# Expert round: order of the next round's ranks, one-hots, gathers and transposes

**Profile.** The page is one execution under the profiler, slowest core; times in us unless marked ns, Lnnn a source line. Parts: engine busy times, 40 slices in busy tenths (PEclk is TensorE's granted clock), DMA queues, the critical chain, the costliest instruction groups (busy, mean ns, idle before and its releaser), DMA issues.

```text
span 422.1 us, 9858 instructions
## 1 busy us (share of the span) xinstructions
PE 384.6 (91%) x3387; PEld 325.6 (77%) x3387; DVE 301.0 (71%) x899; ACT 256.6 (61%) x765; POOL 142.9 (34%) x236
## 2 busy tenths in 40 slices
PE   1969999998999789999999999999999898997897
PEld 1557889898789778888888888888888775677586
DVE  2447356677375487888888888888887787679573
ACT  1644655632656586786768767787768766770413
POOL 3293201167362212224553255433432125211200
PEclk9966999999999999999999999999999999999999
DMA  5940020013243100000000046000000000000003
GB/s 162 307 163 2 1 71 2 0 39 106 61 131 87 30 2 12 0 3 22 16 14 13 13 166 270 15 2 14 1 2 2 2 2 2 1 2 0 2 2 101
DMA packets 18080, 19.40 MB, mean 46 GB/s; under 512 B 2504, under 2 KB 15920, under 8 KB 17520
## 3 DMA queue, kind: packets, MB, share of 16 engines
q1 hardware_dynamic: 17008, 16.68, 12.7%
q0 software_dynamic: 1024, 2.10, 1.7%
HBM read 14.12 MB, written 4.65 MB: 44 GB/s over the span
## 4 chain that ended last, share of the span: by engine, by line
PE 70%; ACT 11%; DVE 9%; issue 6%; DMA 2%; SPq 1%; POOL 0%; ACTq 0%; DVEq 0%
PE ps L651 61%; ACT pb L1446 9%; PE ps L936 6%; DMA bv0r<-in_bv 1%; DVE qk L1899 1%; DVE qk L1983 1%; DMA xload<-xd 1%; SPq L344 1%; DVE qT L1899 1%; ACT pb L1539 1%; PE ps L710 1%; DVE pb L1953 1%; PE ps L668 1%; PE ps L762 1%; DVE kT L1899 0%
## 5 line engine op out<-in xcount | busy, mean ns | idle before, releaser
L1446 ACT ACTIVATE pb<-ps,nmax 128x128 f32<-128x128 f32 x256 | 78.5, 396 | 1.8 <-DVE nmax L1867 1.8
L485 POOL TENSOR_TENSOR rstd<-var,neghalf 128x4 f32<-128x4 f32 x25 | 25.7, 1030 | 142.3 <-DVE var L1583 142.2
L1867 DVE TENSOR_REDUCE nmax<-ps 128x4 f32<-128x512 f32 x64 | 41.2, 685 | 10.4 <-PE ps L651 10.4
L1890 DVE TENSOR_TENSOR pb<-pb,psums 128x512 f32<-128x512 f32 x64 | 45.1, 705 | 2.2
L651 PE MATMUL ps<-w,hid 128*128 128x128 f32 (+1 forms) x348 | 45.4, 276 | 0.5 <-issue 0.2
L1438 ACT COPY pb<-ps 128x512 f32<-128x512 f32 x48 | 26.6, 590 | 29.6 <-PE ps L936 29.6
L651 PEld LDWEIGHTS ps<-w,hid 128*128 128x128 f32 x348 | 42.8, 192 | 2.3 <-issue 1.3
L651 PE MATMUL ps<-pb,v 128*64 128x128 f32 x512 | 35.0, 279 | 1.5 <-DVE pb L1874 1.4
L936 PE MATMUL ps<-ident,pb 128*128 128x128 f32 x256 | 35.2, 280 | 0.5 <-DVE pb L1890 0.5
L651 PEld LDWEIGHTS ps<-pb,v 128*64 128x64 f32 x512 | 27.4, 136 | 7.2 <-issue 3.5
L1446 ACT ACTIVATION_READ_ACCUMULATOR pb<-ps,nmax 128x1 f32 x128 | 32.2, 251 | 0.0
(11 more groups left out here) (299 smaller groups left out, 963.2 us busy)
## 6 DMA issues: line engine op xcount, KB each, us to landing
w<-in_W SPq DMA_DIRECT2D x2, 1024.0 KB, 8.4
ewis<-in_ewi SPq DMA_DIRECT2D x1, 2048.0 KB
ewos<-in_ewo SPq DMA_DIRECT2D x1, 2048.0 KB
xload<-xd SPq DMA_DIRECT2D x23, 64.0 KB, 2.0
yd<-hid SPq DMA_DIRECT2D x11, 128.0 KB, 1.8
xs<-in_x SPq DMA_DIRECT2D x4, 256.0 KB, 6.5
out_x<-xs SPq DMA_DIRECT2D x4, 256.0 KB, 2.9
ctx_all<-in_ctxT SPq DMA_DIRECT2D x4, 192.0 KB, 7.9
```

The lines of the kernel that those rows point to most:

```text
L485: pool.tensor_tensor(rstd[:], var[:], neghalf[:], ALU.pow).then_inc(sem("ln_rstd"), 1)
L1446: last = act.activation(prob[2 * u + a][:, h, :], ps[2 + a][:, h, :], ACT.Exp, bias=nmax[2 * u + a][:, h:h + 1], accum_out=psums[2 * u + a ...
L1867: dve.tensor_reduce(nmax[2 * u + a][:], ps[2 + a][:], AX.X, ALU.max, negate=True)\
L1890: dve.tensor_tensor(prob[k][:], prob[k][:], stretch(psums[k][:].unsqueeze(2), 2, P), ALU.mult)\
```

**Timings so far.**

- time, median of 3 runs: 425.21 us (424.43 to 426.05)
- profiled execution: its own time: 423.87 us
- profiled execution: span: 422.1 us
- TensorE matmuls, busy: 384.6 us (91%)
- VectorE, busy: 301.0 us (71%)
- ScalarE, busy: 256.6 us (61%)

**Computes.**

```python
gate_logits = _ffn(xf, gate_wi, gate_bi, gate_wo, gate_bo)     # 128 logits
topv, topi = jax.lax.top_k(gate_logits, K)                     # K = 2
topv = topv / jnp.sum(topv, axis=-1, keepdims=True)
onehot = (topi[..., None] == jnp.arange(E)).astype(x.dtype)    # E = 8
w = jnp.einsum('nk,nke->ne', topv, onehot)
h = jax.nn.selu(jnp.einsum('nh,ehf->enf', xf, exp_wi) + exp_bi[:, None, :])
out_e = jnp.einsum('enf,efh->enh', h, exp_wo) + exp_bo[:, None, :]
out = jnp.einsum('enh,ne->nh', out_e, w)
x = x + out
```

**Modification.** On VectorE the lowering of the ranks, its cast and the first one-hot stand ahead of the two splits; the additions stand ahead of the fourth one-hot instead of behind it. On TensorE, gathers and transposes of the next round alternate, and the wait for the additions stands behind the third gather instead of the fourth.

```diff
                 scatter(0)
                 scatter(1)
-                for q in range(G):
-                    gather(q, G * (c + 1) + q + 1)
+                gather(0, G * (c + 1) + 1)
+                transpose_pick(c + 1, 0)
+                gather(1, G * (c + 1) + 2)
+                gather(2, G * (c + 1) + 3)
                 pe.wait_ge(sem("E_x"), G * (c + 2))
-                for q in range(G):
-                    transpose_pick(c + 1, q)
+                transpose_pick(c + 1, 1)
+                transpose_pick(c + 1, 2)
+                gather(3, G * (c + 1) + 4)
+                transpose_pick(c + 1, 3)
...
-                split(0)
-                split(1)
-
                 dve.wait_ge(sem("E_ptr"), G * (c + 1))
                 link(dve.tensor_scalar(rank[:], rank[:], -float(BIN), None, ALU.add))
                 link(dve.tensor_copy(rankb[:], rank[:]))
-                for q in range(G):
-                    make_pick(q)
-                for q in range(G):
+                make_pick(0)
+                split(0)
+                split(1)
+
+                def add_back(q):
                     dve.wait_ge(sem("E_back"), G * c + q + 1)
                     xt = xs[:, GT * q:GT * (q + 1), :]
                     dve.tensor_tensor(xt, back_bank[q][:], xt, ALU.add).then_inc(sem("E_x"), 1)
+
+                make_pick(1)
+                make_pick(2)
+                add_back(0)
+                add_back(1)
+                add_back(2)
+                add_back(3)
+                make_pick(3)
```

**Forecast.** TensorE was taken to bound the expert round: from 412.20 us, 7.4 us of gathers and transposes, then one 0.94 us copy, ending about 420.5 instead of 421.85 us. Forecast 423.8 us, range 422.7 to 425.1 us.

**Outcome.** Change in run time: -0.38%.

The changed kernel takes 423.74 us (median of 12 runs, 422.27 to 424.62); the kernel before, run beside it, takes 425.33 us (median of 12, 423.64 to 426.55). The ratio is 0.9962, with a 95% interval of 0.9945 to 0.9978: 1.6 us faster.

What follows compares the result with a forecast made beforehand.

Steps and rivals of the forecast that it cites:

- What ends last is the preparation of a round that never runs, not the additions and the stores: End of the span: ScalarE's copying of the next round's transposes ends last, at 421.85 us; VectorE's additions and stores end earlier.
- The gain is 1.4 us, 423.8 us: Whole kernel: last copy ends at about 420.5 instead of 421.85 us; time 423.8 us, about 0.33% gained.
- 7.4 us of gathers and transposes behind the scatter, then one copy of 0.94 us: TensorE from 412.20 us: 5.40 us of gathers, four transpose groups of about 0.5 us, to about 419.6 us; then ScalarE's copy.
- Ranks and the first one-hot fit into VectorE's idle time ahead of the split: VectorE: 0.52 us of ranks and a 1.16 us one-hot fill 1.93 us idle; split still begins near 405.4 us.
- The last one-hot comes in time behind the additions: VectorE: the fourth one-hot, behind the additions, comes at about 414 us, no later than TensorE needs it.
- the danger named in the prediction: VectorE: ranks and first one-hot overrun, holding split and scatter back over 1.5 us; then 425.5 us; slower given 0.04.

**Why the prediction was right.**

The kernel became 1.6 us faster, and the main cause is TensorE's alternation of gathers and transposes. Before, all four of ScalarE's copies ran in a row behind the last gather, 3.76 us, and two groups of transposes waited for them. Now three copies run beside TensorE's gathers and transposes, TensorE waits for none, and only the last copy, 1.01 us, is left to follow. With TensorE's order alone the kernel ran at 0.9957 of the time before (interval 0.9942 to 0.9971), with VectorE's order alone at 0.9995 (0.9979 to 1.001). Measured for both together: 0.9962, 1.6 us.

Point by point:

- *What ends last is the preparation of a round that never runs, not the additions and the stores.* Shown: without that preparation the kernel took 418.71 us, 5.8 us below the kernel before, and there the stores end the span. With VectorE's order alone the additions ended 2.5 us earlier and the time did not move.
- *The gain is 1.4 us, 423.8 us.* From the round's first matmul to the end of the last copy the profiles show 24.73 us before and 23.26 us after, 1.47 us less; the median is 423.74 us. From the first gather's start the last copy ended after 9.65 us before and after 8.24 us now. The row of copies at the end is 2.75 us shorter, but 1.34 us of this goes back, because three groups of transposes that ran under the copies now stand ahead of the last copy: 1.41 us remain. The other 0.06 us is the scatter, which ended that much earlier.
- *7.4 us of gathers and transposes behind the scatter, then one copy of 0.94 us.* Slightly too much: from the first gather's start to the last transposes' end it was 421.58 - 414.39 = 7.19 us, as the records of neighbouring groups overlap (eight transposes are shown as 0.61 us but occupy 0.46 us of the chain of work that ended last). The copy took 1.01 us. In all it was 8.24 us instead of 8.34 us, so the two errors partly cancel.
- *Ranks and the first one-hot fit into VectorE's idle time ahead of the split.* They did, but barely: the prediction put them at 1.7 us, and they took 1.88 us of the 1.93 us, from 405.69 us, where the instruction ahead of them ended, to the split at 407.57 us. The split starts 8.20 us after the round's first matmul instead of 8.25 us. With a second one-hot in the same place the split, the scatter and the end all came 1.1 us later. So the danger named in the prediction, an overrun that holds the scatter back, was real; it lay one instruction away.
- *The last one-hot comes in time behind the additions.* It ended at 416.42 us, and the gather that needs it started at 419.66 us.

What the prediction did not separate is that VectorE's part of the change, which makes up half of the diff, brings no gain that these runs show in a single round: in neither kernel did a gather of the next round wait for its one-hot. Whether it pays where the loop runs several rounds isn't known, since these inputs give one.

The profiled execution after has a longer span than the one before (422.9 and 422.1 us), though the kernel is faster. By the start of the round it was already 2.25 us late, of which 0.9 us were there by 146 us and about 1.3 us came at 147 to 152 us, where the granted clock fell to 0.50 after an idle time of 1.82 us; the kernel before had the same idle time there without the fall.

**What to carry to other kernels.**

When the chain ends in producer, small buffer, consumer (here transposes, two banks, copies), put other work of the producer between its pieces, so that all but the last consumer step runs under it; what is then left behind is the length of one step, 1.0 us instead of 3.8 us. The gain is smaller than that difference (1.4 us here), since the producer's pieces that used to run under the consumer now count in full. Look also at what the last pass of a loop prepares for the next: here that is 5.8 us of the kernel before, several times what the reordering gained. A kernel that must also serve several rounds would have to leave it out in the last round only, which no run here tried. And compare two traces from the last instruction that both have in common ahead of the change, because the stretch ahead of it can differ by more than the change is worth.

**What the runs showed of the hardware that was not expected.**

The stores of x, four of 256 KB, landed at different speeds. Their times from issue to landing, first with only VectorE's new order, then with only TensorE's new order, then in the changed kernel without its preparation of the next round:

```profile
DMA to landing us min/median/max: 2.4/3.4/4.6
```

```profile
DMA to landing us min/median/max: 2.4/2.8/3.3
```

```profile
DMA to landing us min/median/max: 2.4/2.7/3.1
```

The slow landings (4.6 us at most above, and 4.2 us in the changed kernel and with a second one-hot ahead of the split) belong to the kernels in which the additions stand ahead of the last one-hot; in the kernel before the slowest took 3.3 us. In the traces of just these three kernels a packet of 0.02 MB on the instruction queue falls into the time of the stores. In the kernel before and with TensorE's new order alone it came ahead of them, and without the preparation there was none at that time. In the three, the stores end with a tail of 1.1 to 1.5 us at 18 to 27 GB/s, where 250 to 310 GB/s moved just before: about one sixteenth, an estimate from these rates, which fits one of the core's 16 DMA engines being late with its share. That this packet held it up is argued from six traces that agree; no run moved the packet alone. In the changed kernel the slowest store had landed by 419.9 us, and the last copy ended at 422.63 us, so it costs nothing here.
